# Attention scores computed transposed on column halves of TensorE, and products with values on row halves, on one Trainium2 core

### What does this kernel compute?

```python
# layer 0: x + L0_xattn(layernorm(x), ctx, Wq, bq, Wkv, bkv, Wo, bo)
scores = einsum('blkgd,bmkd->bkglm', q, k) * scale      # per sequence b, group k, head g
attn = softmax(scores, axis=-1)                         # 64 x 64 per sequence and head
o = einsum('bkglm,bmkd->blkgd', attn, v)
x = x + o.reshape(B, L, 4096) @ Wo + bo
# layer 1: the same with rotary positions on q and k and a mask on the scores, no biases
```

### Which lines change?

Scores: for each sequence the stationary operand is k (64 columns) and the moving one q (256 columns, four heads), so keys of an even sequence land on partitions 0 to 63 and of an odd one on 64 to 127. ScalarE copies this to SBUF, and eight TensorE transposes, put after the V projection, bring it into the layout that the softmax had before. Product with V: one matmul for each sequence, 64 rows deep and 256 columns wide, in place of one for each pair with zeros in it; even and odd sequences go to different banks. All of it stands after the four tiles of the output projection. The low and high parts of the transposed probabilities are made by head pair on all 128 partitions; the zeros are no longer written.

```diff
         probs = sb("probs", [P, 2, HB, S])
-        probs_t_hi = sb("probs_t_hi", [P, PAIRS, 2, GH * S], F32R)
-        probs_t_lo = sb("probs_t_lo", [P, 2, 2, GH * S], F32R)
+        probs_t_hi = sb("probs_t_hi", [P, PAIRS, GH * S], F32R)
+        probs_t_lo = sb("probs_t_lo", [P, PAIRS, GH * S], F32R)
         o_hi = sb("o_hi", [P, GH, HALF], F32R)
...
         gate_wide_sb = probs_flat[:, D:].rearrange("p (t n) -> p t n", n=P)
+        scores_t = probs_flat.rearrange("p (b n) -> p b n", b=PAIRS)
         q_by_seq = q[:].rearrange("p a n -> p (a n)").rearrange("p (b h s) -> p b h s", b=HB, h=GH)
...
             return ap.rearrange("p (b s) -> p b s", s=S)
-        def o_view(o, b):
-            return o[:, :, tok(b)].rearrange("p h (b q) -> p b h q", b=2)
+        def turned_heads(ap, hp):
+            return ap[:, :, hp * P:(hp + 1) * P]
+        def o_view(o, d, odd):
+            return o[:, :, 2 * P * d:2 * P * (d + 1)].rearrange("p h (b two q) -> p two b h q", b=2, two=2)[:, odd]
+        def pv_bank(s, d, odd):
+            return bank(s, 11 + 2 * d + odd).rearrange("p (b h q) -> p b h q", b=2, h=GH)
...
                         pe.wait_ge(z_split, HT * (4 * layer_of(a) + 2))
                     else:
-                        pe.wait_ge(a["pt_split"], s * 4)
+                        pe.wait_ge(a["pt_split"], s * 2)
+                    for d in range(2):
+                        for b in (2 * d, 2 * d + 1):
+                            for odd in range(2):
+                                seq = 2 * b + odd
+                                mm = pe.matmul(scores[S * odd:S * odd + S, d, (b % 2) * GH * S:(b % 2 + 1) * GH * S],
+                                               k[:, seq * S:seq * S + S], q_by_seq[:, seq].rearrange("p h s -> p (h s)"),
+                                               start=True, stop=True)
+                        mm.then_inc(a["scores_t_ready"], 1)
+                def turn_scores():
+                    pe.wait_ge(a["scores_t_out"], s * 2 + 2)
                     for hp in range(2):
-                        for b in range(HB):
-                            width = 2 * S if b < HB - 1 else S
-                            mm = pe.matmul(scores[:, hp, b * S:b * S + width],
-                                           q_by_seq[:, b, 2 * hp:2 * hp + 2, :].rearrange("p h s -> p (h s)"),
-                                           k[:, b * S:b * S + width], start=True, stop=True)
+                        for b in range(PAIRS):
+                            mm = pe.transpose(scores[:, hp, tok(b)], scores_t[:, b, hp * P:(hp + 1) * P], ident[:])
                         mm.then_inc(a["scores_ready"], 1)
...
                     if not layer_of(a):
                         pe.wait_ge(ctx_lo_done, 2)
+                turn_scores()
                 if last:
...
                     pe.wait_ge(a["qk_read"], s * 5 + 5 + GH)
                     project_out(a, lambda j: bank(h, j), (0, 1))
-                if last:
-                    project_out(a, lambda j: bank(h, j), (2,))
                 if not last:
                     pe.wait_ge(a["qk_read"], s * 5 + 10)
+                if last:
+                    project_out(a, lambda j: bank(h, j), (2, 3))
+                elif not first:
+                    project_out(a, lambda j: bank(h, j), (2, 3))
                 if tables_too:
...
                 pe.wait_ge(a["v_split"], s + 1)
-                for b in range(PAIRS):
-                    if b % 2 == 0:
-                        pe.wait_ge(a["pt_split"], s * 4 + b + 2)
-                    if b >= 2 and not first:
-                        pe.wait_ge(a["o_added"], s * 4 - 4 + b - 1)
-                    dst = bank(h, 11 + b)
-                    pe.matmul(dst, v_hi[:, b, :], probs_t_hi[:, b, :, :], start=True, stop=False)
-                    pe.matmul(dst, v_hi[:, b, :], probs_t_lo[:, b % 2, :, :], start=False, stop=False)
-                    pe.matmul(dst, v_lo[:, b, :], probs_t_hi[:, b, :, :], start=False, stop=True).then_inc(a["pv_ready"], 1)
-                    if b == 1 and not first:
-                        project_out(a, lambda j: bank(h, j), (3,) if last else (2, 3))
-                    if b == 1 and tables_too:
+                pe.wait_ge(a["pt_split"], s * 2 + 2)
+                for d in range(2):
+                    if d and not first:
+                        pe.wait_ge(a["o_added"], s * 4 - 4 + 2)
+                    for b in (2 * d, 2 * d + 1):
+                        cols = slice((b % 2) * GH * S, (b % 2 + 1) * GH * S)
+                        for v, probs_t, start, stop in ((v_hi, probs_t_hi, True, False), (v_hi, probs_t_lo, False, False),
+                                                        (v_lo, probs_t_hi, False, True)):
+                            for odd in range(2):
+                                rows = slice(S * odd, S * odd + S)
+                                mm = pe.matmul(bank(h, 11 + 2 * d + odd)[:, cols], v[rows, b, :], probs_t[rows, b, :],
+                                               start=start, stop=stop)
+                                if stop and b % 2:
+                                    mm.then_inc(a["pv_ready"], 1)
+                    if d == 0 and tables_too:
                         look_up_tables(1)
...
-                pe.wait_ge(zeros_made, 2)
...
                 n = g + L1_SET * layer_of(a)
                 n_wo = g + GROUPS * layer_of(a)
+                if first:
+                    act.wait_ge(mask_done, 2)
+                    if layer_of(a):
+                        act.wait_ge(bias_added, 2 * TILES)
+                        act.wait_ge(gate_wide_t, 2)
+                else:
+                    act.wait_ge(a["pt_ready"], s * 2)
+                for d in range(2):
+                    act.wait_ge(a["scores_t_ready"], s * 2 + d + 1)
+                    act.activation(scores_t[:, 2 * d:2 * d + 2, :].rearrange("p b n -> p (b n)"), scores[:, d, :], ACT.Copy)\
+                        .then_inc(a["scores_t_out"], 1)
                 for hp in range(2):
...
                     copy_qk(a, g + h, s * 5 + 5, h)
                 act.wait_ge(a["pt_ready"], s * 2 + 2)
-                for second in range(2):
-                    rows = slice(S * second, S * second + S)
-                    act.activation(probs_t_hi[rows, :, second, :].rearrange("p b (a n) -> p b a n", a=2),
-                                   scores[rows, :, :].rearrange("p a (b n) -> p b a n", b=PAIRS),
+                for hp in range(2):
+                    act.activation(turned_heads(probs_t_hi, hp), scores[:, hp, :].rearrange("p (b n) -> p b n", n=P),
                                    ACT.Copy).then_inc(a["pt_hi_ready"], 1)
...
                         norm_root(4 * layer_of(a) + 2)
                     act.wait_ge(a["pv_ready"], s * 4 + b + 1)
-                    act.activation(o_view(o_hi, b), bank(h, 11 + b).rearrange("p (b h q) -> p b h q", b=2, h=GH), ACT.Copy)\
+                    act.activation(o_view(o_hi, b // 2, b % 2), pv_bank(h, b // 2, b % 2), ACT.Copy)\
                         .then_inc(a["o_hi_ready"], 1)
...
             pool.tensor_tensor(tables_lo, probs_flat, tables_hi, ALU.subtract).then_inc(tables_lo_done, 1)
             split_lo(wv_raw, wv_hi, wv_lo, wv_hi_done, 1, wv_lo_done)
-            pool.memset(probs_t_hi[:].bitcast(F32), 0.0).then_inc(zeros_made, 1)
-            pool.memset(probs_t_lo[:].bitcast(F32), 0.0).then_inc(zeros_made, 1)
             pool.wait_ge(row_in, 16)
...
                     add_out(a, s, 0, (0, 1), norm=4 * layer_of(a) + 2)
-                def probs_t_low(two):
-                    for second in range(2):
-                        rows = slice(S * second, S * second + S)
-                        dve.wait_ge(a["pt_hi_ready"], s * 2 + second + 1)
-                        dve.tensor_tensor(probs_t_lo[rows, :, second, :].rearrange("p b (a n) -> p b a n", a=2),
-                                          scores[rows, :, two * 2 * P:(two + 1) * 2 * P].rearrange("p a (b n) -> p b a n", b=2),
-                                          probs_t_hi[rows, 2 * two:2 * two + 2, second, :].rearrange("p b (a n) -> p b a n", a=2),
-                                          ALU.subtract).then_inc(a["pt_split"], 1)
+                def probs_t_low(hp):
+                    dve.wait_ge(a["pt_hi_ready"], s * 2 + hp + 1)
+                    dve.tensor_tensor(turned_heads(probs_t_lo, hp), scores[:, hp, :].rearrange("p (b n) -> p b n", n=P),
+                                      turned_heads(probs_t_hi, hp), ALU.subtract).then_inc(a["pt_split"], 1)
...
                     for b in pairs:
                         dve.wait_ge(a["o_hi_ready"], s * 4 + b + 1)
-                        dve.tensor_tensor(o_view(o_lo, b), bank(h, 11 + b).rearrange("p (b h q) -> p b h q", b=2, h=GH),
-                                          o_view(o_hi, b), ALU.subtract).then_inc(a["o_split"], 1)
```

(15 more changed lines are left out.)

### What does the profiler show before the change?

The page is one execution under the profiler, slowest core; times in us unless marked ns, Lnnn a source line. Parts: engine busy times, 40 slices in busy tenths (PEclk is TensorE's granted clock), DMA queues, the critical chain, the costliest instruction groups (busy, mean ns, idle before and its releaser), DMA issues.

```text
span 1352.0 us, 17393 instructions
## 1 busy us (share of the span) xinstructions
PE 1243.2 (92%) x6136; PEld 1034.2 (76%) x6136; DVE 809.3 (60%) x1883; ACT 439.9 (33%) x692; POOL 406.5 (30%) x251
## 2 busy tenths in 40 slices
PE   5899999999999999999989999999999999996504
PEld 4788888888888888877778888888888888885201
DVE  7433333333333333385877676767676777777998
ACT  3353323343434343432332323222223222136304
POOL 6230303030303030240462525252534344220002
PEclk9899999999999999999989999999999999998857
DMA  6220201010201011020210110102020200000001
GB/s 225 78 71 8 71 8 70 8 70 8 70 8 58 20 33 37 7 58 1 78 70 8 39 40 16 61 0 78 0 78 0 78 0 33 0 2 1 0 0 63
DMA packets 45267, 52.55 MB, mean 39 GB/s; under 512 B 7216, under 2 KB 24752, under 8 KB 45232
## 3 DMA queue, kind: packets, MB, share of 16 engines
q1 hardware_dynamic: 44656, 51.81, 11.5%
q10 hardware_dynamic: 576, 0.28, 0.1%
HBM read 49.98 MB, written 2.10 MB: 39 GB/s over the span
## 4 chain that ended last, share of the span: by engine, by line
PE 83%; DVE 12%; ACT 1%; issue 1%; DMA 1%; POOL 1%; DVEq 0%; SPq 0%; ACTq 0%
PE ring L373 22%; PE ring L375 21%; PE ring L374 21%; PE scores L455 8%; DVE rot L1349 2%; PE ring L519 2%; PE ring L521 2%; PE ring L520 2%; DVE rot L1345 2%; PE scores L490 2%; DVE rot L1347 2%; PE ring L495 1%; DMA wq_raw<-in_wq 1%; PE scores L389 1%; POOL wo_lo L897 1%
## 5 line engine op out<-in xcount | busy, mean ns | idle before, releaser
L1120 DVE TENSOR_TENSOR probs_t_lo<-scores,probs_t_hi 64x512 fp32r<-64x512 f32 x128 | 88.2, 689 | 252.5 <-ACT probs_t_hi L717 226.9
L373 PE MATMUL ring<-wo_hi,o_hi 128*128 128x512 f32 x512 | 203.0, 396 | 0.5 <-POOL wo_lo L897 0.5
L373 PE MATMUL ring<-z_hi,wq_hi 128*128 128x512 f32 x512 | 200.6, 392 | 1.7 <-DVE z_lo L1058 1.7
L375 PE MATMUL ring<-wo_hi,o_lo 128*128 128x512 f32 x512 | 199.8, 390 | 0.0
L375 PE MATMUL ring<-z_hi,wq_lo 128*128 128x512 f32 x512 | 199.7, 390 | 0.0
L374 PE MATMUL ring<-z_lo,wq_hi 128*128 128x512 f32 x512 | 199.7, 390 | 0.0
L374 PE MATMUL ring<-wo_lo,o_hi 128*128 128x512 f32 x512 | 199.3, 389 | 0.0
L1079 DVE TENSOR_TENSOR x<-ring,x 128x512 f32<-128x512 f32 x128 | 88.1, 689 | 116.7 <-PE ring L375 116.7
L739 ACT ACTIVATE o_hi<-ring 128x512 fp32r<-128x512 f32 x128 | 76.0, 597 | 239.9 <-PE ring L521 236.3
L935 POOL TENSOR_TENSOR probs<-probs,row_inv_sb 128x512 f32<-128x512 f32 x64 | 65.5, 1044 | 278.8 <-DVE row_inv_sb L1109 278.7
L717 ACT ACTIVATE probs_t_hi<-scores 64x1024 fp32r<-64x1024 f32 x64 | 65.3, 1020 | 204.2 <-PE scores L490 203.4
(11 more groups left out here) (247 smaller groups left out, 2108.0 us busy)
## 6 DMA issues: line engine op xcount, KB each, us to landing
wq_raw<-in_wq SPq DMA_DIRECT2D x16, 1024.0 KB, 7.2
wo_raw<-in_wo SPq DMA_DIRECT2D x16, 1024.0 KB, 5.3
x<-in_x SPq DMA_DIRECT2D x2, 1024.0 KB, 9.8
wk_raw<-in_wkv SPq DMA_DIRECT2D x8, 256.0 KB, 7.8
wv_raw<-in_wkv SPq DMA_DIRECT2D x8, 256.0 KB, 2.7
wk_raw<-in_wk SPq DMA_DIRECT2D x8, 256.0 KB, 7.3
wv_raw<-in_wv SPq DMA_DIRECT2D x8, 256.0 KB, 2.7
out_x<-x SPq DMA_DIRECT2D x8, 256.0 KB, 2.2
```

The costliest lines, as they stand in the source:

```text
L373: pe.matmul(dst, hi_a[c], hi_b[c], start=(c == 0), stop=False)
L375: last = pe.matmul(dst, lo_a[c], hi_b[c], start=False, stop=stop and c == n - 1)
L1120: dve.tensor_tensor(probs_t_lo[rows, :, second, :].rearrange("p b (a n) -> p b a n", a=2), scores[rows, :, two * 2 * P:(two + 1) * 2 * P]. ...
```

### How fast was the old version?

| what | value |
|---|---|
| median of 3 runs | 1353.42 us |
| lowest and highest | 1350.27 and 1353.54 us |
| the profiled execution's own time | 1353.53 us |
| its span in the profile | 1352.0 us |
| mean granted TensorE clock | 0.966 of full speed |
| VectorE busy | 809.3 us (60%) |
| ScalarE busy | 439.9 us (33%) |
| GpSimd busy | 406.5 us (30%) |
| chain that ended last | TensorE 83%, VectorE 12%, all others 1% or less each |

### What was predicted before the run?

TensorE, 92% busy, was taken to bound the kernel. Changed parts go from 6.40 to 5.0 us a step, 1.4 us less, 45 us over 32 steps; with 4 us added for waits, 1312 us, between 1280 and 1372 us.

### Did it help?

Faster: a run takes 2.7% less time than it did.

The changed kernel takes 1315.18 us (median; 1314.68 to 1315.62) against 1352.71 us before, a ratio of 0.9725 with a 95% interval of 0.9708 to 0.9742: 37.5 us less, where 1312 us was forecast. Its profiled span is 1313.1 us, 38.9 us shorter than the 1352.0 us of before.

The account below looks back on a forecast made before the run.

Parts of the forecast that it names:

- What bounds it: Whole kernel: TensorE bounds it, busy 92% of the span, its matmuls without a gap within a step; VectorE 60%.
- The scores: Scores of each step: 3.68 us before; after, 3.4 us one after another or 1.75 us if both column halves run at once.
- The transposes: Eight added transposes in each step: at most 1.03 us of TensorE's time.
- The product with V: In each step: 2.72 us before; after, 2.0 us taken, between 1.36 with full overlap and 2.72 in a row.
- Changes of array shape: TensorE in each step: 0.2 us for changes of array shape, a guess.
- Sum of a step: Changed parts of one step: 6.40 us before, 5.0 us after, 1.4 us less; 32 times, 45 us.
- The new wait: Transposes wait for ScalarE's two copies, queued behind output copies and, every other step, a split of Wo; 4 us added.
- The rival that the halves would not overlap: Scores near 3.4 us, product 2.72, transposes on top: 0.75 us a step, 24 us, about 1377 us; chance of slower 0.21.

Follow-up runs that it names:

- the halves in turn: The changed kernel with all matmuls of the even sequences ahead of all odd ones in each block, instead of alternating; 1324.48 us, ratio 0.9796.

### Why was the prediction near: the halves do run at once, and misses offset each other?

The main cause of the measured gain, 37.5 us (1352.71 to 1315.18, ratio 0.9725), is that TensorE runs matmuls on two halves of its array at the same time. With the matmuls of the odd sequences moved onto the half of the even ones, same count and shapes, the kernel took 1411.7 us, 96.5 us more than the changed kernel and 60 us more than the kernel before.

- **What bounds it.** The forecast said that TensorE sets the pace in every step. It held: 92% busy before, 90% after, and in an ordinary step the matmuls follow each other without a wait.
- **The scores.** 1.75 us a step was forecast by halving 3.4 us; 1.88 us was measured. The forecast took 3.68 us for the scores of before, a duration that includes overlap; from start to start they took 3.49 us. With both halves' work on one half of the array they take 3.59 us. With the transposed scores, their copies and their transposes as the only change the kernel took 1334.1 us, 17.4 us less than the kernel before, so the scores pay for their transposes.
- **The transposes.** At most 1.03 us a step was forecast, from a duration that includes overlap; they cost 0.79 us from start to start, and the projection behind them takes 0.11 us more than before (13.72 against 13.61).
- **The product with V.** 2.0 us was forecast, on the doubt that 24 loads of weights would hide; 1.61 us was measured, with two matmuls in every 0.12 us. The doubt was needless, even on one half: there the 24 matmuls started 0.12 us apart, loads included. TensorEngine Tiling (Array Packing) of the Trainium skill, Key Properties, has tiles load and multiply in parallel, and the trace agrees: loads for the two halves start within 0.01 us of each other, beside matmuls in flight.
- **Changes of array shape.** 0.2 us a step was guessed. A change into the halves shows 0.31 to 0.32 us between two starts where 0.227 us is usual, and the next start comes 0.11 us late as well; a change out of them looks the same. Splitting the product into two blocks again, one more change in and one more out, added 0.43 us a step and about 10 us to the kernel, so a border between full and half size costs about 0.2 us. In the changed kernel the borders of a step show as about 0.5 us, already inside the times of its parts: 0.20 us in the product beyond twelve slots of 0.118 us, 0.15 in the scores beyond eight of 0.216, and 0.10 and 0.04 in the output projection ahead of them and the V projection behind. The same section of the Trainium skill says that a change of tiling mode drains the engine; a loss at each border is what the trace shows.
- **Sum of a step.** 1.4 us less was forecast, 45 us over 32 steps; 1.68 us was measured (34.91 to 33.23), 54 us. The product with V was set 0.4 us too high and the transposes 0.24 us; against that, the scores of before were set 0.19 us too high and those of after 0.13 us too low.
- **The new wait.** 4 us was added for ScalarE's copies. They end 0.5 us before they are needed in an ordinary step with the split of Wo; all waits for them come to 1.7 us. A wait that was not forecast came instead: TensorE stands 1.74 us in each layer's last step for the low part of Wo, 3.5 us in all against 0.5 before.
- **What failed.** The forecast multiplied one ordinary step by 32 and put VectorE off the path. In each layer's last step no projection of the next step's queries and keys covers the product with V, and the change put VectorE's low parts of its result behind the normalisation: TensorE idled 7.2 and 5.3 us, and its granted clock fell to 0.50 (1.2 GHz) in these waits and stayed there for the first matmuls behind them. The two layer ends grew by 16.4 us. With the old order in those two steps alone the kernel took 1301.9 us, 13.3 us less. The first step of layer 1 gave 5.4 us back the other way (28.64 to 23.26 us), where before TensorE waited 3.2 and 1.5 us and ran at clocks of 0.57 and 0.50, and now waits once there, for 3.0 us, at 1.00; why it gained so much was not tested.

So that 1312 us came near 1315 us is luck in part. The mechanism held, but 41 us was forecast to go and 38.9 us of span went because misses cancelled: the steps inside the layers gave 52.7 us and not 45, the 4 us of waits hardly came, 2.6 us more went between and behind the layers, and the layer ends took 16.4 us. The rival that the halves would not overlap, at 1377 us, did not come true, and its price was too low: with the overlap taken away the kernel took 1411.7 us. A step is then 1.40 us longer than before the change, where the rival had 0.75: 24 matmuls of 256 columns take 3.06 us and not the 2.72 us of 12 with 512 columns, and the scores 3.59 us, 0.1 more than before and not 0.28 less. The layer ends are in it as well.

### What carries over to other kernels?

Products that use half of the array's rows or columns can be packed two at a time, also with f32 and fp32r operands, and the even and odd ones need not alternate strictly (with the halves in turn the kernel took 9.3 us more, against 96.5 us with one half alone); put them in as few blocks as the schedule allows, since each border between full and half size costs about 0.2 us. A change that is good in the steady step has to be read again in the first and last one, where the work that covered its latency is missing: here the same block gained about 10 us inside the layers and lost 13 at their ends. And in a queue that works in order, what the next matmul needs goes ahead of the normalisation of other data.

### What did the runs show of the hardware?

- Matmuls on different halves do not start in program order. With six even ones written ahead of six odd ones, 24 matmuls of the product with V took 15 slots, six with one matmul and nine with two, against 12 when they alternate. TensorE: Matmul & The Clock Gate of the Trainium skill, The mechanism, calls matmuls strictly first in, first out in their starts; here the measurement says otherwise for two halves, since starts in program order would leave 21 slots.
- Column halves with f32 operands, each matmul of two records, overlap as fully as row halves with fp32r: 16 scores records of 256 columns in 1.88 us, 3.59 us when all are on one half.
- The clock does not follow from the length of one wait. A wait of 2.95 us ahead of the product with V left the granted clock at 1.00 in the changed kernel, and one of 2.94 us at the same place, in the kernel with the last step's order put back, ended at 0.50 (1.2 GHz): the pairs of the product behind it start 0.21 us apart and not 0.12. Layer 1's first step took 23.26 us in the one and 24.50 us in the other.
